# A two-layer graph network with expert layers: the first table normed on two engines, x loaded first, the edge ranges last, and layer 0's one-hot rows made by four instructions with ones in PSUM

## The chip, the cores and the metric

The kernel runs on one core of a Trainium2 chip. The metric is the device time of one execution in microseconds (us). The kernel before took 5493.79 us, the median of three runs (5488.26, 5493.79 and 5500.29). Its engines are TensorE (PE, with its weight loads as PEld), VectorE (DVE), ScalarE (ACT), GpSimd (POOL) and SyncE (SP, which issues most DMAs).

## The reference

There are 6250 nodes with 256 features each and 200000 edges, sorted by destination. Four residual layers follow each other, all in float32:

```python
edge_index = jnp.stack([src, dst])
x = x + _L0_gnn_ref(_layernorm(x, axis=-1), src, dst, edge_weight, L0_gnn_weight)
x = x + _L0_ffn_ref(_layernorm(x, axis=-1)[None], ...)[0]
x = x + _L1_gnn_ref(_layernorm(x, axis=-1), L1_gnn_W, L1_gnn_W_root, L1_gnn_bias, edge_index, edge_type_8)
x = x + _L1_ffn_ref(_layernorm(x, axis=-1)[None], ...)[0]
```

The first graph layer is the one that the change touches:

```python
def _layernorm(x, axis=-1, eps=1e-05):
    m = jnp.mean(x, axis=axis, keepdims=True)
    v = jnp.var(x, axis=axis, keepdims=True)
    return (x - m) / jnp.sqrt(v + eps)

msgs = x[edge_src] * edge_val[:, None]
agg = jax.ops.segment_sum(msgs, edge_dst, num_segments=x.shape[0])
return agg @ weight
```

The first expert layer routes all nodes to the same two of eight experts. The second graph layer takes a mean per edge type and multiplies by one matrix per type. The second expert layer picks two of eight experts for each node.

## The kernel before, in words

The nodes are 50 tiles of 128. The edges are padded to 392 groups of 512 (four times 128). The program has these stages:

1. **Start.** SP issues the loads: the destinations as rows (`dst_rows`, line 493), the nodes X in five chunks of ten tiles (line 496), then the edges' sources, destinations, types and weights, the types again in another layout, and some weights (lines 497 to 504). DVE takes the least and greatest destination of each group of edges from `dst_rows` (lines 987 and 988), which SP writes to memory and reads back as `tile_range` on one partition (line 509) and as `all_lo` on all partitions (line 510, shown as S<-range_dram, since `all_lo` lies in the buffer of S). For each chunk of X, DVE takes the statistics (lines 996 and 999), POOL the power -1/2 (line 444), and DVE norms the ten tiles into `acc` (line 1006). SP writes each normed chunk to `table0` in memory (line 516). DVE then makes the relative destinations `dst_rel` (line 1018), the step table `turns` (lines 1023 to 1035), the layer 1 indices (line 1039), eight arrays `hot` of edge types (line 1044) that SP writes out with a ring of two buffers (line 520), and clears `acc` (line 1047).
2. **Graph layer 0.** For every group, POOL issues four indirect DMAs (line 256), each of which gathers 128 rows of 1 KB from `table0` into `G`. Before the four it waits on the semaphore `added`, so that it is at most 8 groups ahead of DVE's adding (RINGS is 8), and on `idx`, the indices that ACT copied into `idx_slot` (line 272). ACT scales the gathered rows by the edges' weights (line 275). DVE makes the one-hot matrix S of the relative destinations, 128 edges by 4 times 128 nodes, with one instruction (line 286, helper `one_hot`), and eight columns of edge types beside the rows (line 299, `types`). PE multiplies S by the rows into PSUM (line 354), and DVE adds the product to `acc` (line 305). A group whose edges reach into a further tile is multiplied once more for it (`rel_node`, line 330). A turn is 8 groups; whenever the groups of two tiles are done, a step multiplies by the layer's weight and adds to X (lines 1053 to 1066).
3. **Middle.** The first expert layer and the table of the second graph layer, `table1`.
4. **Graph layer 1.** The same loop, with a `table1` of 51 MB, no scaling, and a one-hot that is made with four instructions of `scalar_tensor_tensor` (line 292), each of which multiplies the comparison by the inverse counts that PE has left in PSUM.
5. **End.** Nodes are sent to blocks by expert, multiplied, gathered back and combined (`combine`, line 1386 and on), then stored.

Each engine runs its own instruction stream in the order written, with semaphores between them; no scheduler orders them. SP's DMAs go into one queue in the order in which SP issues them. The element `rm` is another name for the buffer `var_eps`, and `dst_rows` lies in the first slots of `G`.

Of the kernel before, what the change touches and what calls it, by code (L numbers as in the profile page):

```python
# [5 lines left out]
P = 128  # L6
N = 6250
D = 256
# [8 lines left out]
CHUNKS = 5  # L17
CT = NT // CHUNKS
RINGS = (8, 8)
TURNS = NG // RINGS[1]  # L20
# [26 lines left out]
def gnn_ffn_two_layers(nc, x, src, dst, typ, wgt, dst_flat, typ_flat, W_gnn0, Wr, br, W1_0, b1_0, W2_0, b2_0,  # L47
# [12 lines left out]
    with ctx:  # L60
# [99 lines left out]
        with ExitStack() as last:  # L160
# [47 lines left out]

            "consts consts2 hot_ready range_all_in edges_in turns_ready range_ready range_out range_in table0_stats table0_rstd "
            "table0_normed table0_out "  # L210

# [18 lines left out]
        y_blk_out = [sem(f"y_blk_out{k}") for k in range(XR)]  # L230
        y_back = [[sem(f"y_back{n}_{k}") for k in range(YGR[n])] for n in range(2)]
        types_in = [sem(f"types_in{k}") for k in range(TYPE_RING)]
# [46 lines left out]
        def dve_turn(dve, layer, i):  # L279
# [3 lines left out]
            def one_hot(g, rel, slot, inverse_counts, ps):  # L283
                dve.drain()
                if layer == 0:
                    return nc.vector.tensor_tensor(  # L286
                        S[:, slot, :, :], iota[:, :].unsqueeze(1).to_broadcast([P, 4, P]),
                        rel(0, 4).unsqueeze(2).to_broadcast([P, 4, P]), ALU.is_equal)

                inverse_counts()  # L290
                for j in range(4):
                    last = nc.vector.scalar_tensor_tensor(  # L292
                        out=S[:, slot, j, :], in0=iota[:, :], scalar=rel(j, 1),
                        in1=ps[:, j * P:(j + 1) * P], op0=ALU.is_equal, op1=ALU.mult)
                return last
# [131 lines left out]
        def _(pool):  # L427
# [43 lines left out]
            for n, tiles in enumerate(SETS):  # L471
# [3 lines left out]
                for i, t in enumerate(tiles):  # L475
                    if i >= YGR[n]:

                        pool.wait_ge(s["o_ready"], t - YGR[n] + 1)
                    for c in range(2):
                        pool.indirect_dma_start(  # L480
                            yg[n][:, i % YGR[n], c, :], None, ybuf[n][:, :],
                            bass.IndirectOffsetOnAxis(ap=place[:, c, t:t + 1], axis=0),
                        ).then_inc(y_back[n][i % YGR[n]], 16)
                if n == 0:
# [4 lines left out]
        def _(sp):  # L489

            for r in range(4):
                sp.sem_inc(y_out[r], 16)
            sp.dma_start(dst_rows[:, :, :], dst_flat.rearrange("(a r c) -> r a c", a=4, c=GE)).then_inc(s["range_in"], 16)
            for c in range(CHUNKS):
                tiles = slice(c * CT, (c + 1) * CT)
                sp.dma_start(X[:, tiles, :], tiles_of(x)[:, tiles, :]).then_inc(x_in[c], 16)
            sp.dma_start(src_i[:, :], src).then_inc(s["edges_in"], 16)
            sp.dma_start(dst_i, dst).then_inc(s["edges_in"], 16)
# [5 lines left out]
            sp.dma_start(br_sb[:, :], br.rearrange("(a n) -> a n", a=1)).then_inc(s["gate_in"], 16)  # L504

            sp.wait_ge(s["range_ready"], 1)
            sp.dma_start(range_dram.rearrange("(a r) c -> r a c", a=4), range_i[:, :, :]).then_inc(s["range_out"], 16)
# [3 lines left out]
                         .to_broadcast([P, NG * 2])).then_inc(s["range_all_in"], 16)  # L511

            for c in range(CHUNKS):
                tiles = slice(c * CT, (c + 1) * CT)
                sp.wait_ge(s["table0_normed"], c + 1)
                sp.dma_start(tiles_of(table0)[:, tiles, :], acc[:, tiles, 0:D]).then_inc(s["table0_out"], 16)

# [107 lines left out]
        def _(act):  # L625

            act.wait_ge(s["edges_in"], 80)
            act_first_rows(0)

            act.wait_ge(s["turns_ready"], 1)  # L630
# [334 lines left out]
        def _(dve):  # L965
# [19 lines left out]

            dve.wait_ge(s["range_in"], 16)
            v.tensor_reduce(range_n[:, :, 0:1], dst_rows[:, :, :], AX.X, ALU.min)
            v.tensor_reduce(range_n[:, :, 1:2], dst_rows[:, :, :], AX.X, ALU.max)
            dve.drain()
            v.tensor_scalar(range_i[:, :, :], range_n[:, :, :], 7, None, ALU.arith_shift_right).then_inc(s["range_ready"], 1)  # L990

            for c in range(CHUNKS + 1):
# [10 lines left out]
                if c >= 1:  # L1003
                    dve.wait_ge(s["table0_rstd"], c)
                    for t in range((c - 1) * CT, c * CT):
                        v.tensor_scalar(acc[:, t, 0:D], X[:, t, :], mv[:, t, 0:1], rstd[:, t:t + 1],
                                        ALU.subtract, ALU.mult)
                    dve.drain().then_inc(s["table0_normed"], 1)

            dve.drain().then_inc(seg[0]["added"], RINGS[0])  # L1010
            dve.wait_ge(s["edges_in"], 80)
            v.tensor_copy(dst_rel[:, :], dst_i)
# [33 lines left out]
            dve.wait_ge(s["table0_out"], 16 * CHUNKS)  # L1046
            v.memset(acc[:, :, :], 0.0)
            dve.reg_mov(extra_dve, 0)
            with dve.Fori(0, NB) as b:
# [337 lines left out]
            def combine(n, t):  # L1387
                i = t - SETS[n].start
                dve.wait_ge(y_back[n][i % YGR[n]], 32 * (i // YGR[n] + 1))
                for c in range(2):  # L1390
# [71 lines left out]
```

## Time and profile before

| | |
|---|---|
| median of 3 runs | 5493.79 us |
| the profiled execution | 5495.17 us, span 5493.3 us |
| start of the first gather of layer 0 | 60.0 us |
| start of the last gather of layer 0 | 2068.67 us |
| gathers of layer 1, first and last start | 2919.07 us and 4883.01 us |
| busy over the span | PE 68%, DVE 35%, ACT 27%, POOL 59% |

The profile is of one execution. The span is what the hardware profiler saw between the first and the last instruction; the profiled execution's own time is 1.9 us longer. A row of the grouped view gives the busy time of its instructions, the mean of one, and the idle time of the engine before them with what ended it. `issue` there means that the engine waited for nothing that the profile shows.

### The profile page before, as it was taken

The page shows a single profiled execution, that of the slowest core. Times are in us where ns is not written, and L with a number is a line of the kernel's source. Part 1 is how long each engine was busy: PE and PEld are TensorE (multiplying, and loading weights), DVE is VectorE, ACT ScalarE, POOL GpSimd, SP SyncE. Part 2 cuts the span into 40 slices and gives each one's busy share as a digit, 9 for nine tenths or more (in the row PEclk, how much of TensorE's full clock was granted, in tenths as well). Part 3 has the DMA queues.
Part 4 walks back from the last instruction along what each step waited for, and adds up shares of the span by engine and source line. Part 5 has one row for each costly group of instructions (what it writes and reads, how often), then busy time and mean ns, then how long its engine had stood idle before and what let it go on. Part 6 is the DMA issues. An engine that isn't in the chain of part 4 may idle for free.

```text
span 5493.3 us, 67002 instructions
## 1 busy us (share of the span) xinstructions
PE 3733.9 (68%) x14536; PEld 2718.9 (49%) x14537; DVE 1907.6 (35%) x5629; ACT 1462.8 (27%) x3485; POOL 3255.2 (59%) x3403
## 2 busy tenths in 40 slices
PE   2656666566655666999996665666666665659994
PEld 1444444444444444666664444444444444438884
DVE  6333333333333332323222444443444444440022
ACT  2444444444444442232321111111110010002331
POOL 5777777777777770000005777777777777773023
PEclk9777768877778777999997877878777777769997
DMA  6333333333333332222223333333333333338785
GB/s 213 103 102 102 103 102 102 102 102 103 102 103 102 103 104 71 93 94 92 96 89 116 111 110 110 110 110 110 110 108 111 110 110 110 111 107 276 243 266 191
DMA packets 319603, 661.00 MB, mean 120 GB/s; under 512 B 69935, under 2 KB 162609, under 8 KB 319130
## 3 DMA queue, kind: packets, MB, share of 16 engines
q0 software_dynamic: 160720, 440.09, 27.9%
q1 hardware_dynamic: 158710, 219.25, 11.8%
q14 instruction: 144, 1.18, 0.1%
q8 instruction: 29, 0.48, 0.0%
HBM read 560.96 MB, written 117.77 MB: 124 GB/s over the span
## 4 chain that ended last, share of the span: by engine, by line
PE 37%; POOL 32%; issue 15%; DVE 5%; DVEq 4%; DMA 4%; ACT 3%; ACTq 1%; POOLq 1%; SPq 0%
POOL G L256 30%; PE bank L354 13%; PE bank L856 6%; PE bank L937 4%; PE bank L950 4%; PE bank L838 3%; PE bank L827 3%; DMA G<-table,idx_slot 3%; ACT G L275 1%; PE bank L770 1%; PE bank L782 1%; POOL xbuf L467 1%; POOL G L480 1%; DVE acc L305 1%; PE bank L348 1%
## 5 line engine op out<-in xcount | busy, mean ns | idle before, releaser
L256 POOL DMA_INDIRECT G<-table,idx_slot x3136 | 3017.7, 962 | 1002.9 <-issue 969.9
L354 PE MATMUL bank<-G,S 128*128 128x264 f32 (+1 forms) x7040 | 2197.6, 470 | 1414.5 <-ACT G L275 611.3
L354 PEld LDWEIGHTS bank<-G,S 128*128 128x128 f32 x7040 | 1563.1, 232 | 1924.2 <-issue 1412.9
L305 DVE TENSOR_TENSOR acc<-acc,bank 128x264 f32 (+1 forms) x880 | 374.2, 425 | 1587.9 <-PE bank L354 1556.9
L275 ACT ACTIVATE G<-G,w_e 128x256 f32<-128x256 f32 x1568 | 666.7, 496 | 0.0
L292 DVE SCALAR_TENSOR_TENSOR S<-iota,dst_rel,bank 128x128 f32<-128x128 f32 x1568 | 441.0, 343 | 316.8 <-issue 290.8
L453 POOL TENSOR_TENSOR ln_rs<-ln_ve,minus_half 128x2 f32<-128x2 f32 x50 | 34.9, 698 | 783.3 <-DVE ln_ve L1186 783.3
L272 ACT COPY idx_slot<-idx 128x4 int32 x392 | 73.2, 193 | 1523.8 <-DMA G<-table,idx_slot 1509.2
L856 PE MATMUL bank<-Wrel,hnT 128*128 128x512 f32 x800 | 353.6, 595 | 3.4 <-ACT Y L685 2.7
L272 ACT COPY idx_slot<-src_i 128x4 int32 x392 | 74.6, 190 | 834.6 <-DMA G<-table,idx_slot 833.9
L286 DVE TENSOR_TENSOR S<-iota,dst_rel 128x512 f32<-128x512 f32 x392 | 272.8, 696 | 64.4 <-issue 64.4
L348 PE MATMUL bank<-inv_room,qh 24*128 x1760 | 190.4, 241 | 87.5 <-issue 87.5
L856 PEld LDWEIGHTS bank<-Wrel,hnT 128*128 128x128 f32 x800 | 150.6, 191 | 173.9 <-issue 167.8
L348 PEld LDWEIGHTS bank<-inv_room,qh 24*128 24x128 bf16 x1760 | 114.4, 103 | 243.6 <-issue 243.6
L937 PE MATMUL bank<-G 128*128 128x256 f32 x1008 | 231.2, 383 | 4.1 <-DMA G<-in_W 3.0
L950 PE MATMUL bank<-wx,qh 128*128 128x256 f32 x1008 | 227.7, 379 | 0.0
L685 ACT COPY Y<-bank 128x512 f32<-128x512 f32 x200 | 117.2, 586 | 410.6 <-PE bank L856 404.8
L480 POOL DMA_INDIRECT wx<-ybuf,wx x48 | 45.4, 947 | 285.8 <-DMA ybuf<-S 187.5
L950 PEld LDWEIGHTS bank<-wx,qh 128*128 128x128 f32 x1008 | 191.5, 190 | 26.0
L937 PEld LDWEIGHTS bank<-G 128*128 128x128 f32 x1008 | 188.8, 192 | 28.4 <-issue 3.4
L1383 DVE TENSOR_TENSOR S<-bank,G 128x512 f32<-128x512 f32 x63 | 43.5, 691 | 421.5 <-PE bank L950 421.5
L838 PE MATMUL bank<-Wsel,hT 128*128 128x256 f32 x800 | 179.3, 382 | 12.8 <-ACT hT L670 12.8
(205 smaller groups left out, 2508.8 us busy)
## 6 DMA issues: line engine op xcount, KB each, us to landing
table<-Y SPq DMA_DIRECT2D x200, 256.0 KB, 2.1
G<-table,idx_slot POOLq DMA_INDIRECT x3136, 2.8
wx<-in_W SPq DMA_DIRECT2D x65, 512.0 KB, 5.8
G<-in_W SPq DMA_DIRECT2D x63, 512.0 KB, 6.7
G<-xbuf SPq DMA_DIRECT2D x63, 256.0 KB, 6.3
ybuf<-S SPq DMA_DIRECT2D x63, 256.0 KB, 6.1
qh<-hot_dram SPq DMA_DIRECT2D x588, 16.0 KB
G<-in_b SPq DMA_DIRECT2D x63, 128.0 KB, 4.9
```

The costliest lines, as they stand in the source:

```text
L256: pool.indirect_dma_start(G[:, k, j, 0:D], None, table[:, :], bass.IndirectOffsetOnAxis(ap=idx_slot[:, k, j:j + 1], axis=0),).then_inc(gat ...
L275: last = nc.scalar.activation(G0[:, k, j, 0:D], G0[:, k, j, 0:D], ACT.Copy, scale=w_e[:, bass.ds(g * 4 + j, 1)])
L286: return nc.vector.tensor_tensor(S[:, slot, :, :], iota[:, :].unsqueeze(1).to_broadcast([P, 4, P]), rel(0, 4).unsqueeze(2).to_broadcast([P ...
L292: last = nc.vector.scalar_tensor_tensor(out=S[:, slot, j, :], in0=iota[:, :], scalar=rel(j, 1), in1=ps[:, j * P:(j + 1) * P], op0=ALU.is_e ...
L305: return nc.vector.tensor_tensor(rows, rows, ps[:, 0:width], ALU.add)
L348: last = pe.matmul(ps[:, j * P:(j + 1) * P], TT[:, k // 2, k % 2 * 4 + j, :], invT[:, bass.ds(t * P, P)], start=True, stop=True)
L354: last = pe.matmul(ps[:, 0:width], S[:, slot, j, :], G[:, k, j, 0:width], start=(j == 0), stop=(j == 3))
L827: mm = pe.matmul(bank[1 + u % 2][:, v * TOK:(v + 1) * TOK], Wsel1[:, n, k, f * P:(f + 1) * P], h0T[:, k, :], start=(k == 0), stop=(k == KD ...
L838: mm = pe.matmul(bank[3][:, t * D:(t + 1) * D], hT[:, n, f, t * P:(t + 1) * P], Wsel2[:, n, f, :], start=(n == 0 and f == 0), stop=(n == 1 ...
L856: mm = pe.matmul(bank[4 + r % 2][:, :], hnT[:, k, t * P:(t + 1) * P], Wrel[:, k, r * 2 * D:(r + 1) * 2 * D], start=(k == 0), stop=(k == KD ...
L937: mm = pe.matmul(bank[2 + 2 * (j % 2) + u][:, v * TOK:(v + 1) * TOK], W1s[:, j % XR, k, f * P:(f + 1) * P], xT[:, j % 2, k, :], start=(k = ...
L950: mm = pe.matmul(bank[6 + j % 2][:, t * D:(t + 1) * D], qh[:, j % 2, f, t * P:(t + 1) * P], W2s[:, j % XR, f, :], start=(f == 0), stop=(f ...
```

## The change

There are four edits.

- **One-hot in layer 0.** The single `tensor_tensor` over 128x512 (both inputs in SBUF) is replaced by the four `scalar_tensor_tensor` of 128x128 that layer 1 uses. The second input is bank 7 of PSUM, whose first 128 columns hold ones, written once before the loop.
- **Norm of the first table.** Of each chunk's ten tiles DVE norms four (`CT_DVE`), and ACT norms six as `rstd * x + shift`, for which DVE makes `shift = -mean * rstd` first. SP waits for both engines before it writes a chunk.
- **Order of the start.** SP issues X ahead of `dst_rows`; the ranges are taken by DVE after the norm, and SP writes and reads them back after the five writes of the table. ACT's first indices wait for `src` alone (`src_in`), which used to be one of five loads on one semaphore.
- **Semaphores.** `y_back` of the two sets of the last stage share eight semaphores rather than having fourteen; the counts waited for are adjusted, and the order of the work is the same.

```diff
             def one_hot(g, rel, slot, inverse_counts, ps):
                 dve.drain()
-                if layer == 0:
-                    return nc.vector.tensor_tensor(
-                        S[:, slot, :, :], iota[:, :].unsqueeze(1).to_broadcast([P, 4, P]),
-                        rel(0, 4).unsqueeze(2).to_broadcast([P, 4, P]), ALU.is_equal)
-
-                inverse_counts()
+                if layer == 1:
+                    inverse_counts()
                 for j in range(4):
                     last = nc.vector.scalar_tensor_tensor(
                         out=S[:, slot, j, :], in0=iota[:, :], scalar=rel(j, 1),
-                        in1=ps[:, j * P:(j + 1) * P], op0=ALU.is_equal, op1=ALU.mult)
+                        in1=(bank[7][:, 0:P], ps[:, j * P:(j + 1) * P])[layer], op0=ALU.is_equal, op1=ALU.mult)
                 return last
...
-            sp.dma_start(dst_rows[:, :, :], dst_flat.rearrange("(a r c) -> r a c", a=4, c=GE)).then_inc(s["range_in"], 16)
             for c in range(CHUNKS):
                 tiles = slice(c * CT, (c + 1) * CT)
                 sp.dma_start(X[:, tiles, :], tiles_of(x)[:, tiles, :]).then_inc(x_in[c], 16)
-            sp.dma_start(src_i[:, :], src).then_inc(s["edges_in"], 16)
+            sp.dma_start(dst_rows[:, :, :], dst_flat.rearrange("(a r c) -> r a c", a=4, c=GE)).then_inc(s["range_in"], 16)
+            sp.dma_start(src_i[:, :], src).then_inc(s["src_in"], 16)
...
+            for c in range(CHUNKS):
+                tiles = slice(c * CT, (c + 1) * CT)
+                sp.wait_ge(s["table0_normed"], c + 1)
+                sp.wait_ge(s["table0_scaled"], c + 1)
+                sp.dma_start(tiles_of(table0)[:, tiles, :], acc[:, tiles, 0:D]).then_inc(s["table0_out"], 16)
+
             sp.wait_ge(s["range_ready"], 1)
...
-
-            for c in range(CHUNKS):
-                tiles = slice(c * CT, (c + 1) * CT)
-                sp.wait_ge(s["table0_normed"], c + 1)
-                sp.dma_start(tiles_of(table0)[:, tiles, :], acc[:, tiles, 0:D]).then_inc(s["table0_out"], 16)
...
-            act.wait_ge(s["edges_in"], 80)
+            for c in range(CHUNKS):
+
+                act.wait_ge(s["table0_shift"], c + 1)
+                for t in range(c * CT + CT_DVE, (c + 1) * CT):
+                    last = nc.scalar.activation(acc[:, t, 0:D], X[:, t, :], ACT.Identity, bias=rm[:, t:t + 1],
+                                                scale=rstd[:, t:t + 1])
+                last.then_inc(s["table0_scaled"], 1)
+
+            act.wait_ge(s["src_in"], 16)
             act_first_rows(0)
+            act.wait_ge(s["edges_in"], 64)
...
                 if c >= 1:
                     dve.wait_ge(s["table0_rstd"], c)
-                    for t in range((c - 1) * CT, c * CT):
+                    tiles = slice((c - 1) * CT, c * CT)
+                    v.scalar_tensor_tensor(out=rm[:, tiles], in0=mv[:, tiles, 0], scalar=-1.0, in1=rstd[:, tiles],
+                                           op0=ALU.mult, op1=ALU.mult).then_inc(s["table0_shift"], 1)
+                    for t in range((c - 1) * CT, (c - 1) * CT + CT_DVE):
                         v.tensor_scalar(acc[:, t, 0:D], X[:, t, :], mv[:, t, 0:1], rstd[:, t:t + 1],
                                         ALU.subtract, ALU.mult)
                     dve.drain().then_inc(s["table0_normed"], 1)
 
+            dve.wait_ge(s["range_in"], 16)
+            v.tensor_reduce(range_n[:, :, 0:1], dst_rows[:, :, :], AX.X, ALU.min)
...
             v.memset(acc[:, :, :], 0.0)
+            v.tensor_copy(bank[7][:, 0:P], ones[:, :])
```

The queue of SP at the program's start, from the last weight loads on, before the change (`S<-range_dram` is `all_lo`):

```order
L503 DMA Wr_sb<-in_Wr 128x2x8
L504 DMA br_sb<-in_br 1x8
L507 DMA range_dram<-range_i 98x4x2
L509 DMA tile_range<-range_dram 1x784
L510 DMA S<-range_dram 128x784
L516 DMA table<-acc 128x10x256 x5
L520 DMA hot_dram<-inv_room 128x1568 x8
```

After the change:

```order
L500 DMA Wr_sb<-in_Wr 128x2x8
L501 DMA br_sb<-in_br 1x8
L507 DMA table<-acc 128x10x256 x5
L510 DMA range_dram<-range_i 98x4x2
L512 DMA tile_range<-range_dram 1x784
L513 DMA S<-range_dram 128x784
L518 DMA hot_dram<-inv_room 128x1568 x8
```

The five writes of the table (`table<-acc`) moved from behind the ranges' way through memory to ahead of it. (The load of X ahead of `dst_rows` stands in the diff.)

DVE at the start, from the cast of the identity on, before the change:

```order
L983 CAST identb<-ident 128x128
L987 TENSOR_REDUCE range_n<-G 98x4
L988 TENSOR_REDUCE range_n<-G 98x4
L990 TENSOR_SCALAR range_i<-range_n 98x8
L996 BN_STATS x_stats<-wx 128x6 x10
L999 BN_AGGR mv<-x_stats 128x2 x10
```

After the change, at the end of the norm loop:

```order
L1007 SCALAR_TENSOR_TENSOR var_eps<-mv,rstd 128x10
L1010 TENSOR_SCALAR acc<-wx,mv,rstd 128x256 x4
L1015 TENSOR_REDUCE range_n<-G 98x4
L1016 TENSOR_REDUCE range_n<-G 98x4
L1018 TENSOR_SCALAR range_i<-range_n 98x8
L1023 CAST dst_rel<-wx 128x1568
L1025 CAST wx<-wx 128x1568
L1027 TENSOR_SCALAR S<-S 128x392
```

The two reductions over `dst_rows` and the shift stood ahead of the first statistics and now stand behind the last norm, of which DVE has four tiles instead of ten.

DVE at the start of a turn of layer 0, before the change (types for two groups, then the one-hot of the first):

```order
L299 ISA
L299 TENSOR_TENSOR G<-iota,wx 128x4x8
L299 ISA
L299 TENSOR_TENSOR G<-iota,wx 128x4x8
L286 ISA
L286 TENSOR_TENSOR S<-iota,dst_rel 128x512
```

After the change:

```order
L296 ISA
L296 TENSOR_TENSOR G<-iota,wx 128x4x8
L296 ISA
L296 TENSOR_TENSOR G<-iota,wx 128x4x8
L289 ISA
L289 SCALAR_TENSOR_TENSOR S<-iota,dst_rel,bank 128x128
L289 ISA
L289 SCALAR_TENSOR_TENSOR S<-iota,dst_rel,bank 128x128
```

Four instructions with a PSUM input (`bank`) stand where one over 128x512 stood; each has an address instruction (ISA) of its own.

## Rows read from the trace of the kernel before

**Rows 1.** The page: busy share of each engine, and POOL in 40 slices.
```profile
PE 3733.9 (68%) x14536; PEld 2718.9 (49%) x14537; DVE 1907.6 (35%) x5629; ACT 1462.8 (27%) x3485; POOL 3255.2 (59%) x3403
POOL 5777777777777770000005777777777777773023
```

**Rows 2.** Who POOL waited for, 100 to 2069 us: total, times, longest.
```profile
POOL G L256 <- issue: 455.5, 1495, 0.3
POOL G L256 <- DVE acc L305: 13.7, 45, 0.3
```

**Rows 3.** Engines over stretches; the last has groups 8 to 391 of layer 0.
```profile
core 0: us, PE busy (x) PEld busy (x) DVE busy (x) ACT busy (x) POOL busy (x), PEclk, DMA share, GB/s
6.00:24.00 18.00, 0.00 (x0) 0.00 (x0) 17.39 (x59) 0.00 (x0) 4.21 (x2) 1.00 1.10 349
24.00:34.50 10.50, 0.00 (x0) 0.00 (x0) 10.16 (x43) 0.00 (x0) 2.21 (x1) 1.00 1.02 411
34.50:39.00 4.50, 0.00 (x0) 0.00 (x0) 4.31 (x20) 0.86 (x8) 2.22 (x1) 1.00 0.08 7
39.00:58.50 19.50, 0.00 (x0) 0.00 (x0) 18.63 (x48) 0.00 (x0) 2.22 (x1) 1.00 1.02 357
106.00:2069.00 1963.00, 1185.48 (x3732) 850.02 (x3730) 631.02 (x1551) 829.73 (x2060) 1495.30 (x1536) 0.79 0.36 103
```

**Rows 4.** Line 256 alone, layer 1, groups 8 to 391: POOL busy, clock, DMA.
```profile
2959.00:4884.00 1925.00, 1455.09 (x1536) 0.78 0.39 110
```

**Rows 5.** Timeline, layer 0: start us, us, engine line op [idle before <-releaser].
```profile
95.75 0.43 DVE L305 TENSOR_TENSOR acc<-acc,bank 128x264 f32 x1 [3.33 <-PE bank L354]
96.45 0.69 DVE L286 TENSOR_TENSOR S<-iota,dst_rel 128x512 f32<-128x512 f32 x1 [0.16 <-issue]
96.61 1.35 POOL L256 DMA_INDIRECT G<-table,idx_slot  x1 [0.30 <-issue]
99.05 0.69 DVE L286 TENSOR_TENSOR S<-iota,dst_rel 128x512 f32<-128x512 f32 x1 [0.16 <-issue]
99.52 1.04 POOL L256 DMA_INDIRECT G<-table,idx_slot  x1 [0.30 <-issue]
105.96 0.95 POOL L256 DMA_INDIRECT G<-table,idx_slot  x1 [0.30 <-issue]
```

**Rows 6.** Timeline, layer 1: a one-hot across the start of a gather.
```profile
2980.29 1.12 DVE L292 SCALAR_TENSOR_TENSOR S<-iota,dst_rel,bank 128x128 f32<-128x128 f32 x4 [0.27 <-issue]
2980.46 0.94 POOL L256 DMA_INDIRECT G<-table,idx_slot  x1 [0.30 <-issue]
```

**Rows 7.** DVE by line and form, layer 0, 100 to 2069 us.
```profile
L286 DVE TENSOR_TENSOR S<-iota,dst_rel 128x512 f32<-128x512 f32 x388 | 270.0, 696 | 63.7 <-issue 63.7
L299 DVE TENSOR_TENSOR G<-iota,wx 128x32 f32<-128x32 f32 x387 | 72.9, 191 | 135.0 <-issue 135.0
L286 DVE TENSOR_TENSOR S<-iota,rel_node 128x512 f32<-128x512 f32 x48 | 33.2, 692 | 3.6
```

**Rows 8.** Timeline of the start.
```profile
10.75 3.36 DVE L996 BATCH_NORM_STATS2 x_stats<-wx 128x6 f32<-128x256 f32 x10
15.03 0.17 DVE L1002 TENSOR_SCALAR var_eps<-mv 128x10 f32<-128x10 f32 x1
42.88 6.75 DVE L1006 TENSOR_SCALAR acc<-wx,mv,rstd 128x256 f32<-128x256 f32 x20
37.24 0.35 SPq L510 DMA_DIRECT2D S<-range_dram  x1
51.79 0.36 DVE L1016 TENSOR_SCALAR S<-S 128x392 f32<-128x392 int32 x1
60.00 2.46 POOL L256 DMA_INDIRECT G<-table,idx_slot  x1 [14.73 <-issue]
```

**Rows 9.** What SP's queue waited for, 0 to 62 us, and an issue's landing (us).
```profile
SPq L509 <- DMA range_dram<-range_i: 11.5, 1, 11.5
S<-range_dram SPq DMA_DIRECT2D x1, 392.0 KB, 4.2
```

More of the change, by code:

```diff
@@ L18 @@
 CT = NT // CHUNKS
+CT_DVE = 4
 RINGS = (8, 8)
@@ L207, in gnn_ffn_two_layers @@
         s = {n: sem(n) for n in (
-            "consts consts2 hot_ready range_all_in edges_in turns_ready range_ready range_out range_in table0_stats table0_rstd "
-            "table0_normed table0_out "
+            "consts consts2 hot_ready range_all_in src_in edges_in turns_ready range_ready range_out range_in table0_stats table0_rstd "
+            "table0_shift table0_normed table0_scaled table0_out "
             "update_in gate_in agg_copied aggT_ps aggT_sb agg_ps x1_var x1_sd inv_ready invT_ps invT_sb "
@@ L230, in gnn_ffn_two_layers @@
         y_blk_out = [sem(f"y_blk_out{k}") for k in range(XR)]
-        y_back = [[sem(f"y_back{n}_{k}") for k in range(YGR[n])] for n in range(2)]
+        y_back = [sem(f"y_back{k}") for k in range(max(YGR))]
         types_in = [sem(f"types_in{k}") for k in range(TYPE_RING)]
@@ L482, in _ @@
                             bass.IndirectOffsetOnAxis(ap=place[:, c, t:t + 1], axis=0),
-                        ).then_inc(y_back[n][i % YGR[n]], 16)
+                        ).then_inc(y_back[i % YGR[n]], 16)
                 if n == 0:
@@ L984, in _ @@
             dve.drain().then_inc(s["consts2"], 1)
[L986 to L990, printed above, removed]
             for c in range(CHUNKS + 1):
@@ L1008, in _ @@
                     dve.drain().then_inc(s["table0_normed"], 1)
+            dve.wait_ge(s["range_in"], 16)
+            v.tensor_reduce(range_n[:, :, 0:1], dst_rows[:, :, :], AX.X, ALU.min)
+            v.tensor_reduce(range_n[:, :, 1:2], dst_rows[:, :, :], AX.X, ALU.max)
+            dve.drain()
+            v.tensor_scalar(range_i[:, :, :], range_n[:, :, :], 7, None, ALU.arith_shift_right).then_inc(s["range_ready"], 1)
             dve.drain().then_inc(seg[0]["added"], RINGS[0])
-            dve.wait_ge(s["edges_in"], 80)
+            dve.wait_ge(s["edges_in"], 64)
             v.tensor_copy(dst_rel[:, :], dst_i)
@@ L1388, in combine @@
                 i = t - SETS[n].start
-                dve.wait_ge(y_back[n][i % YGR[n]], 32 * (i // YGR[n] + 1))
+                earlier = len(range(i % YGR[0], len(SETS[0]), YGR[0])) if n == 1 and i % YGR[1] < YGR[0] else 0
+                dve.wait_ge(y_back[i % YGR[n]], 32 * (earlier + i // YGR[n] + 1))
                 for c in range(2):
```

## The prediction

> **What bounds the kernel now.** I read the page's busy shares first. PE leads with 68% and POOL has 59% [rows 1], but POOL's 40 slices show two long stretches at 7 tenths, which are the two graph layers. What ends last there is read from POOL's waits: in layer 0, from 100 to 2069 us, it waited 455.5 us in 1495 pieces for nothing that the profile shows, never longer than 0.3 us, and 13.7 us in 45 pieces of the same 0.3 us after DVE's adding [rows 2]. So it never really waits: it issues a gather, pauses 0.30 us, issues the next. PE is busy for 1185 of 1963 us in this stretch [rows 3]. Layer 0's length is the number of gathers times the length of one, and PE, ACT and DVE lie beside it.
>
> Next, what one gather takes. In layer 0 the 1536 gathers from the ninth group on (106 to 2069 us) are 1495.30 us of POOL's time, 973.5 ns each [rows 3]. The same 1536 in layer 1 are 1455.09 us, 947.3 ns each [rows 4]. The difference is 40.2 us, for the same instruction of the same line with the same pause behind it.
>
> The timeline shows where it comes from. A one-hot of DVE (line 286, 0.69 us) starts at 96.45 and runs to 97.14; the gather that starts inside it, at 96.61, takes 1.35 us; the one at 105.96, with nothing of this kind across its start, takes 0.95. The one-hot at 99.05 ends at 99.74, and the gather at 99.52 takes 1.04 [rows 5]. The excess over 0.947 follows the time from the gather's start to the one-hot's end, less some 0.14 us: 0.53 gives 0.40, 0.22 gives 0.09. I went through the timeline of all of layer 0 from 100 us on. Of 1540 gathers 172 are over 0.97 us, 42.8 us over in sum; 160 of these, with 41.4 us, have a line 286 running from before their start to 0.15 us behind it; line 1066, which also has two SBUF inputs, has 1.1 us. Line 299, 191 ns long [rows 7], delays none: whenever it crosses a start it is over before 0.14 us have passed. In layer 1 the same reading finds 341 gathers whose start lies under the four instructions of line 292, as at 2980.46, under a one-hot of 2980.29 to 2981.41, which takes 0.94 [rows 6]. None of the 341 is longer than 0.97 us.
>
> **The one-hot.** It goes from a form with two SBUF inputs that delays gathers to the form of line 292, with one input in PSUM, that does not. 436 instructions (388 and 48 [rows 7]) go, 1744 come. What the gathers get back is the difference of the two layers, 40.2, plus 2.2 us of small excess that layer 1 has from its own steps, less 1.4 us that stays in layer 0 (line 1066 and a copy): 41.0 us. As a check, 436 one-hots by the chance to lie across a start, (0.69 - 0.14) of a period of 1.28, by a mean of half of 0.55, are 51 us; the count of the timeline, 41.4, is the better figure since the places aren't random.
>
> The cost on DVE: a group's one-hot takes 1.12 us instead of 0.69 [rows 5, 6], 0.43 more. DVE is at 631 of 1963 us in layer 0 [rows 3], so its mean load goes to 631 + 436 x 0.43 = 818 us. The one-hot of a group is made ahead of the adding of the group before, and queued behind it are PE's product and that adding. It only matters where the pipeline drains, and the end of that is POOL's wait for `added`. I compared each group's adding with the start of the gathers eight groups later: the least distance in layer 0 is 9.8 us, at the first group (adding done at 96.18, gather at 105.96 [rows 5]), and next to it 9.9 at a step's end. 0.43 us at a turn's start, and twice that with a second tile, leave over 8 us. I take 0 for it. Bounds: 0 and, if each of 49 turns did wait for it, 49 x 0.43 = 21 us.
>
> A rule of the Trainium skill speaks against this edit. Its page "SBUF — State Buffer", section "Who interferes with whom", says that a `tensor_tensor` with two SBUF inputs takes only the read side of the port pair shared with GpSimd, that writing descriptors needs the write side, and that such an instruction was therefore not seen to stall DMAs (it marks this as inferred). By that sentence line 286 would cost the gathers nothing and this term would be 0. The 160 long gathers under it say otherwise. The same section's other rule, that two SBUF inputs contend with a GpSimd instruction that reads SBUF, would fit, as the gather reads `idx_slot` at its start; by this the term is as above.
>
> **The start.** Before, the loads ran at 349 GB/s and then 411 until 34.5 us, the queue was empty until 39 (7 GB/s), and the table's writes with `all_lo` ran at 357 GB/s until 58.5; the first gather started at 60.00 [rows 3, 8]. The writes had waited for the ranges' way through memory: SP sat 11.5 us on the write of the ranges [rows 9], which was queued behind the loads.
>
> After, DVE's work on a chunk is 4.5 us from the statistics' start to the variance's end (10.75 to 15.2), some 0.2 for the shift, taken as the variance's 0.17, and 4 x 0.34 = 1.4 for its tiles (20 take 6.75), 6.0 us instead of 7.9 [rows 8]. X is first in the queue, so its first chunk (1.3 MB at 349 GB/s, 3.8 us, from about 3 us) is there at 7 to 8 us instead of DVE's start at 10.75 [rows 8], and the fifth at about 23. The last norm ends at 38 to 40 us, instead of 49.6. ACT's norming of a tile isn't in the trace. I take DVE's 0.34 us, 2.0 us for the six tiles of a chunk, beside DVE's next statistics; at twice that the last chunk is ready at 42 us. So the chunks are ready before the queue is free for them: the loads still end at 34.5 us, and 6.55 MB at 357 GB/s take 18.3 us, to 52.8. With the same 1.5 us behind it the first gather starts at 54.3, 5.7 us sooner. Bounds: 4.5 (the gap alone) to 8.
>
> But the moved ranges now come last on the other path. DVE's reductions end near 44 us; their write is queued behind the table's, lands 2.5 us after 52.8 (before, the loads ended at 34.5 and SP went on at 37.0, just ahead of `all_lo` at 37.24 [rows 8]), and `all_lo` lands 4.2 us after its issue [rows 9]: 59.5 to 60.5 us. DVE's line 1016 waits for it and started at 51.79 before [rows 8], when `all_lo` had long been there. So everything behind it, the step table, the layer 1 indices, the eight `hot` arrays with their round trips and the clearing of `acc`, shifts by about 8.4 us. The first adding goes from 96.18 to 96.18 + 8.4 + 0.4 = 105.0. POOL, 5.7 us sooner, would want to start the ninth group at 105.96 - 5.7 = 100.3, and waits 4.8 us there. The ninth group starts at about 105.1, 0.9 us sooner than before. Of the gain at the first gather nearly all is given back. I take -1.
>
> **The rest.** The semaphores of the last stage change no order: 0. The copy of ones to PSUM is one 128x128 instruction in the shifted chain, 0.2 us. The middle, layer 1 and the end are not touched, and nothing of them reaches into layer 0: 0.
>
> **The sum.** -41.0 and -1 make -42 against the profiled execution's 5495.17, that is 5453.2. That execution was 1.4 us above the median of 5493.79, so against the runs it is 5451.8. I give 5452.
>
> **Rivals.**
> - The ranges land early enough, so that POOL's own start decides: if their small write doesn't wait for the table's, DVE's chain starts near where it did, the ninth group starts 5.7 us sooner and the time is 5494 - 41 - 5.7 = 5447. For it: nothing in the trace shows a small write passing; against: the 11.5 us of [rows 9].
> - The DVE chain is later than I think, because `all_lo` and the `hot` writes now share the DMA engines with the gathers, and DVE's two-input instructions run against POOL: each us goes straight to the end. 8 us more make 5460.
> - The one-hot isn't what lengthens the gathers, but something else of layer 0, such as its small table. Then only the start's 1 us remains: 5493. Against it: the excess follows the overlap gather by gather [rows 5]. (The first of the two rules of the Trainium skill's page "SBUF — State Buffer" would lead here.)
> - The slower side: the four instructions hold POOL off as the one did, since each still reads SBUF for `iota` and its scalar column. They last 1.12 us, so a gather's start is under one in 0.98 of 1.25 us, 436 x 0.78 = 342 times, by 0.49 us on the mean: 168 us in place of 41, and the time is 5493 + 127 = 5620. It is slower from the point at which a one-hot costs the gathers more than 42 / 436 = 0.10 us over what it does now. Against it stand the 341 gathers of layer 1 [rows 6].
>
> **How the numbers follow.** The forecast has 0.62, with a range of its own of 5447 to 5458. Ranges early 0.13, chain later 0.18, one-hot not the cause 0.04, slower 0.03. The terms' bounds (start -6 to +8, the one-hot 38 to 42, the runs' own spread of some 6 us about a median) give 5441 to 5463. What a measurement of this kernel can tell from no change is about 0.2%, 11 us. The forecast, the early and the late case are all faster by more than that (0.93), the third case is no change with a small part of a late one (0.04), and the last is slower (0.03).
>
> **What would show it.** In the profile after: the mean of a gather in layer 0 at about 948 ns; four instructions at 1.12 us for a one-hot, and no gather over 0.97 us under one; the first gather at 54 us; a wait of POOL for DVE's adding of about 5 us at the ninth group, which starts near 105; the last gather of layer 0 near 2027 instead of 2068.67. It would be wrong if the mean of a gather stays at 970 or more, if POOL waits for `added` at turns, or if the ninth group starts after 114 us.

## The result and the profile after

After the change the kernel takes 5461.03 us (median of 5 runs, 5455.86 to 5461.94) against 5491.46 for the kernel before beside it, a ratio of 0.9941 with a 95% interval of 0.9926 to 0.9955. That is 30 us less, where 42 were forecast: 5461 lies inside the stated range of 5441 to 5463 and outside the 5447 to 5458 that the forecast had for itself. The profiled execution took 5461.94 us with a span of 5460.1, 33.2 us less than the profiled one before; that one was itself some 4 us above its kernel's median.

Cut at the gathers' starts, the two profiled executions compare like this (us; the columns after the first two are the difference and what I had predicted for it):

| stretch | before | after | difference | predicted |
|---|---|---|---|---|
| program start to the ninth group's first gather | 105.96 | 106.80 | +0.8 | -1 |
| from there to the last gather of layer 0 | 1962.7 | 1922.1 | -40.6 | -41.0 |
| from there to the first gather of layer 1 | 850.4 | 856.1 | +5.7 | 0 |
| gathers of layer 1 | 1963.9 | 1965.0 | +1.1 | 0 |
| from the last gather to the end | 610.3 | 610.2 | -0.1 | 0 |

The grouped view of POOL over the same 1536 gathers (line 257 is line 256 of before), with the mean in ns after the busy time:

```profile
L257 POOL DMA_INDIRECT G<-table,idx_slot x1536 | 1454.6, 947 | 473.6 <-issue 451.5 <-DVE acc L302 21.5 <-ACT idx_slot L273 0.6
```

It was 1495.30 us before [rows 3] and is now what layer 1 had [rows 4]. The idle time in the row is the pause of 0.30 us after each gather, and one wait. The timeline shows a gather whose start lies under a one-hot that runs from 138.64 to 139.76:

```profile
138.64 1.12 DVE L289 SCALAR_TENSOR_TENSOR S<-iota,dst_rel,bank 128x128 f32<-128x128 f32 x4 [0.17 <-issue]
139.31 0.95 POOL L257 DMA_INDIRECT G<-table,idx_slot  x1 [0.30 <-issue]
```

Before, such a gather took 1.35 us [rows 5], and the longest 1.47. Counted as in the prediction (the one-hot runs from before the gather's start to more than 0.15 us behind it), 336 gathers of layer 0 start under one of the new one-hots, and none is longer than 0.97 us. The same count finds 183 in the kernel before, of which 160 are longer.

POOL's waits now have one long entry:

```profile
POOL G L257 <- issue: 452.1, 1484, 0.3
POOL G L257 <- DVE acc L302: 21.5, 52, 5.2
```

The 5.2 us are at the ninth group. The timeline of the start:

```profile
7.32 3.36 DVE L997 BATCH_NORM_STATS2 x_stats<-wx 128x6 f32<-128x256 f32 x10 [4.48 <-DMA wx<-in_x]
36.32 1.38 DVE L1010 TENSOR_SCALAR acc<-wx,mv,rstd 128x256 f32<-128x256 f32 x4
46.37 3.63 SPq L510 DMA_DIRECT2D range_dram<-range_i  x1
55.72 0.35 SPq L513 DMA_DIRECT2D S<-range_dram  x1
56.41 1.18 POOL L257 DMA_INDIRECT G<-table,idx_slot  x1 [20.21 <-issue]
59.90 0.37 DVE L1027 TENSOR_SCALAR S<-S 128x392 f32<-128x392 int32 x1 [15.19 <-DMA S<-range_dram]
105.49 0.43 DVE L302 TENSOR_TENSOR acc<-acc,bank 128x264 f32 x1 [2.88 <-PE bank L351]
106.80 0.95 POOL L257 DMA_INDIRECT G<-table,idx_slot  x1 [5.19 <-DVE acc L302]
```

Read from the bottom: the ninth group waits for the first adding, which ends at 105.92 instead of 96.18 [rows 5]; behind that is DVE's chain from 59.90, which began at 51.79 before [rows 8]; DVE stood 15.19 us idle ahead of it for `all_lo`, which SP issued at 55.72, behind the writes of the table. The first gather is 3.6 us sooner, and POOL gives that back. The queue has no gap any more; from 34.5 to 39 us its share of the DMA engines was 0.08 [rows 3] and is 1.06:

```profile
34.50:39.00 4.50, 0.00 (x0) 0.00 (x0) 3.50 (x9) 4.50 (x10) 1.70 (x1) 1.00 1.06 378
```

What I hadn't seen coming is on DVE, between the last two steps of layer 0. The timeline of DVE before:

```profile
2089.30 0.48 DVE L1066 SCALAR_TENSOR_TENSOR wx<-wx,rstd 128x256 f32<-128x256 f32 x1 [0.17 <-issue]
2091.65 0.43 DVE L1053 COPY aggS<-acc 128x512 f32 x1 [1.87 <-issue]
```

and after:

```profile
2049.55 0.48 DVE L1078 SCALAR_TENSOR_TENSOR wx<-wx,rstd 128x256 f32<-128x256 f32 x1 [0.16 <-issue]
2058.89 0.43 DVE L1065 COPY aggS<-acc 128x512 f32 x1 [8.86 <-issue]
```

DVE has nothing to wait for that the profile shows, and stands still for 8.86 us rather than 1.87. POOL has issued its last gather of the layer by then, so nothing hides it. The table of DMA queues has a row `instruction`, which I read as packets that bring program code to the engines. From 100 us to the last adding of layer 0 it says, before:

```profile
q14 instruction: 1, 0.01, 0.0%
```

After (packets, MB, share of the DMA engines):

```profile
q14 instruction: 117, 0.96, 0.2%
```

Five more packets lie between 2040 and 2065 us, four of them inside the standstill. The table doesn't name the engine that they are for. A like standstill is in front of the first group after the other steps. The long gaps ahead of `types` are 48: the 25 that follow an adding are 1.8 to 1.9 us in both kernels, and the 23 that follow a step went from 3.5 us to 8.0 to 8.9, so that all 48 sum to 240 us instead of 126. There POOL's lead of eight groups hides it, all but once: the least distance between a group's adding and the gather that waits for it, 9.8 us before, fell to nothing at 1870.01, where POOL waits for 1.05 us:

```profile
1870.01 0.94 POOL L257 DMA_INDIRECT G<-table,idx_slot  x1 [1.05 <-DVE acc L302]
```

### The profile page after: what moved, and what is told of

Its sections match the earlier page's. It is cut to its first block, busy times and chain, and to the rows that moved or that the text cites. A ratio compares the mean times of both kernels' runs of the same rounds, so it can differ in the third digit from the quotient of the medians.

```text
span 5460.1 us, 69510 instructions
## 1 busy us (share of the span) xinstructions
PE 3704.2 (68%) x14536; PEld 2692.4 (49%) x14537; DVE 2094.3 (38%) x6925; ACT 1475.7 (27%) x3515; POOL 3212.0 (59%) x3403
## 4 chain that ended last, share of the span: by engine, by line
PE 39%; POOL 27%; issue 16%; DVE 6%; DVEq 5%; DMA 4%; ACT 2%; POOLq 1%; SPq 0%; ACTq 0%
POOL G L257 26%; PE bank L351 15%; PE bank L863 6%; PE bank L957 4%; PE bank L944 4%; PE bank L845 3%; PE bank L834 3%; DMA G<-table,idx_slot 2%; PE bank L789 1%; DVE S L289 1%; PE bank L777 1%; DVEq L241 1%; POOL xbuf L464 1%; POOL G L477 1%; DVE acc L302 1%
## 5 line engine op out<-in xcount | busy, mean ns | idle before, releaser
L257 POOL DMA_INDIRECT G<-table,idx_slot x3136 | 2974.9, 949 | 1015.6 <-issue 976.8
L351 PE MATMUL bank<-G,S 128*128 128x264 f32 (+1 forms) x7040 | 2163.4, 463 | 1402.0 <-DVE S L289 1002.0
L351 PEld LDWEIGHTS bank<-G,S 128*128 128x128 f32 x7040 | 1535.2, 228 | 1903.5 <-issue 1466.5
L289 DVE SCALAR_TENSOR_TENSOR S<-iota,dst_rel,bank 128x128 f32<-128x128 f32 x3136 | 880.5, 343 | 312.5 <-issue 285.0
L834 PE MATMUL bank<-h0T,wx 128*128 128x256 f32 x800 | 180.2, 384 | 1.4 <-ACT h0T L669 1.4
```

The lines of the kernel that those rows point to most:

```text
L257: pool.indirect_dma_start(G[:, k, j, 0:D], None, table[:, :], bass.IndirectOffsetOnAxis(ap=idx_slot[:, k, j:j + 1], axis=0),).then_inc(gat ...
L289: last = nc.vector.scalar_tensor_tensor(out=S[:, slot, j, :], in0=iota[:, :], scalar=rel(j, 1), in1=(bank[7][:, 0:P], ps[:, j * P:(j + 1) ...
L351: last = pe.matmul(ps[:, 0:width], S[:, slot, j, :], G[:, k, j, 0:width], start=(j == 0), stop=(j == 3))
L834: mm = pe.matmul(bank[1 + u % 2][:, v * TOK:(v + 1) * TOK], Wsel1[:, n, k, f * P:(f + 1) * P], h0T[:, k, :], start=(k == 0), stop=(k == KD ...
```

## The experiments

All times are medians of 5 or more runs; each ratio is to the kernel before, run beside it on the same chip. The experiments ran on three chips, on which the kernel before had medians of 5492.27 us (x1_start, x2_onehot, x4_iota and x6_pad), 5499.11 (x3_sbuf, x5_early and x7_shift) and 5489.16 (the last four), so kernels of different chips are compared by their ratios.

### The start alone, and the one-hot alone

`x1_start` is the change with the old one-hot:

```diff
-                if layer == 1:
-                    inverse_counts()
-                for j in range(4):
-                    last = nc.vector.scalar_tensor_tensor(... in1=(bank[7][:, 0:P], ...)[layer] ...)
+                if layer == 0:
+                    return nc.vector.tensor_tensor(S[:, slot, :, :], iota[:, :].unsqueeze(1)..., rel(0, 4)..., ALU.is_equal)
...
-            v.tensor_copy(bank[7][:, 0:P], ones[:, :])
```

> The change with layer 0's one-hot left as it was: only the start is new. Theory (of the 33 us between the two profiled executions the gathers of layer 0 gave 40.6 and the start none): the first gather near 56.4 us, POOL waits some 4.5 us at the ninth group, whose first gather starts near 106.2 (before 105.96, after the change 106.80); a gather of layer 0 has a mean of 973 ns; time within 3 us of the kernel before (5488 to 5495). Rival (the start's earlier first gather is worth its own 3.6 us or more): ninth group near 102, time 5487 or less and 4 us under before.

Measured: 5495.27 us, ratio 1.0007 (0.9998 to 1.0016). The first gather starts at 56.11, POOL waits 3.52 us at the ninth group, which starts at 105.81, and the mean gather is 974 ns. The new start is worth nothing that can be told, as expected.

`x2_onehot` is the kernel before with only the new one-hot:

```diff
+            v.tensor_copy(bank[7][:, 0:P], ones[:, :])
...
-                    return nc.vector.tensor_tensor(...)
+                for j in range(4):
+                    last = nc.vector.scalar_tensor_tensor(... in1=(bank[7][:, 0:P], ...)[layer] ...)
```

> The kernel before with only the one-hot of layer 0 changed. Theory: mean of a gather of layer 0 948 ns, ninth group at 105.9 without a wait, last gather of layer 0 40.5 us sooner than before; of this some 6 us given back at the last step of layer 0, where DVE stands still for about 8.9 us (1.9 before) while instructions are fetched; time 33 to 36 us under before, 5456 to 5459, and 1 to 3 us under the whole change. Rival (the fetch comes from the start's changes, not from the one-hot's added instructions): the gap before the last step stays 1.9 us and the time is 40 us under before, 5451.

Measured: 5451.95 us, ratio 0.9923 (0.9909 to 0.9936), 40 us under before. The gathers are as expected, 947 ns, but the gap before the last step is 1.93 us, and over the whole program there are 35 instruction packets where the change has 155. The rival hit the time to 1 us. My theory was wrong as stated: the instructions that the one-hot adds don't bring the fetch by themselves.

### What holds a gather off

`x4_iota` goes back to one instruction over 128x512 and moves its other input to PSUM:

```diff
-            v.tensor_copy(bank[7][:, 0:P], ones[:, :])
+            v.tensor_copy(bank[7][:, 0:P], iota[:, :])
...
+                if layer == 0:
+                    return nc.vector.tensor_tensor(
+                        S[:, slot, :, :], bank[7][:, 0:P].unsqueeze(1).to_broadcast([P, 4, P]),
+                        rel(0, 4).unsqueeze(2).to_broadcast([P, 4, P]), ALU.is_equal)
```

> The whole change, but the one-hot of layer 0 is a single tensor_tensor over 128x512 again, with iota read from PSUM in place of SBUF. Theory (a DVE instruction with two SBUF inputs holds off a gather's start, one with a PSUM input does not, whatever its form; the gaps at turns come from the number of instructions): the single instruction takes about 0.70 us, no gather over 0.97 us under it, mean of a gather 948 ns; turn gaps after a step back to 3.5 us from 8.3 and the last step's gap to 1.9 from 8.9; time 6 to 8 us under the whole change, 5453 to 5455. Rival (the form tensor_tensor is what delays): mean 973 ns and 5493.

Measured: 5450.64 us, some 3 us under what was expected, ratio 0.9923 (0.9910 to 0.9937). There are 34 instruction packets, and the last step's gap is 2.01 us. The grouped view of its DVE:

```profile
L287 DVE TENSOR_TENSOR S<-bank,dst_rel 128x512 f32<-128x512 f32 x392 | 271.3, 692 | 64.3 <-issue 64.3
```

The instruction has the form and the length of before's [rows 7], and a gather under it is not late, as the timeline shows at 248.20:

```profile
248.20 0.69 DVE L287 TENSOR_TENSOR S<-bank,dst_rel 128x512 f32<-128x512 f32 x1 [0.16 <-issue]
248.59 0.95 POOL L257 DMA_INDIRECT G<-table,idx_slot  x1 [0.30 <-issue]
```

By the count above 180 gathers start under it and none is over 0.97 us, where before 160 of 183 were. So it is not the form that delays.

`x3_sbuf` is the converse: the change, with the ones read from SBUF.

```diff
-                        in1=(bank[7][:, 0:P], ps[:, j * P:(j + 1) * P])[layer], op0=ALU.is_equal, op1=ALU.mult)
+                        in1=(ones[:, :], ps[:, j * P:(j + 1) * P])[layer], op0=ALU.is_equal, op1=ALU.mult)
```

> The whole change with the second input of layer 0's four instructions read from ones in SBUF instead of PSUM; form, count and place of the instructions are the same. Theory (the second SBUF input is what holds off the start of a gather): gathers that start under the four are late again. If POOL gets in between two of the four, the excess is up to 0.15 us each, some 342 times, 25 to 35 us in sum and 5485 to 5497; if it must wait for the end of all four, a mean of 0.49 us, 168 us in sum and 5620 to 5635. I lean to the second, since they follow each other without a gap. Rival (where the second input lies doesn't matter, the four-instruction form is what helped): 948 ns a gather and 5461.

Measured: 5485.25 us, ratio 0.9973 (0.9961 to 0.9984), 0.3 points above the change's. 168 of 344 gathers that start under a one-hot are over 0.97 us again, now late by 0.09 us on the mean, 16 us in sum, and the mean gather is 957 ns:

```profile
139.82 1.14 DVE L289 SCALAR_TENSOR_TENSOR S<-iota,dst_rel,ones 128x128 f32<-128x128 f32 x4 [0.16 <-issue]
139.93 1.05 POOL L257 DMA_INDIRECT G<-table,idx_slot  x1 [0.30 <-issue]
```

Theory and rival part clearly: the place of the second input decides. Of my two sizes the smaller was right, though I had leaned to the larger, and its 25 to 35 us were about twice too large. That 5485 lies at the end of its 5485 to 5497 is luck, as this chip was slower for the kernel before too. The gather at 139.93 is 0.10 us late; had it waited for the end of the four at 140.96, it would be some 0.9 us late. So POOL gets in between two of the four. The rule of the Trainium skill's page "SBUF — State Buffer" (section "Who interferes with whom"), that an instruction with two SBUF inputs contends with a GpSimd instruction that reads SBUF, agrees with x3_sbuf and x4_iota. Its remark that a `tensor_tensor` was not seen to stall DMAs, which it calls inferred, doesn't hold for this indirect DMA: the 160 late gathers of before took 41.4 us more.

### What makes the standstills

`x6_pad` is x4_iota with nine one-element writes per group, which give DVE's loop of layer 0 the length that it has after the change (234 instructions from the load of the turns to the step's first copy; 162 in before and in x4_iota):

```diff
+                    if layer == 0:
+                        for n_ in range(9):
+                            nc.vector.memset(pad_t[:, n_:n_ + 1], 0.0)
```

> x4_iota with nine more tiny DVE instructions (memset of one element) per group of layer 0, so that DVE's loop over steps has exactly as many instructions as after the change (234 from the load of turns to the step's first copy, 162 before). Theory: gathers stay at 948 ns, but the gaps after a step return to about 8.3 us and the last step's to about 8.9; time 6 to 8 us above x4_iota, as after the change (5460). Rival (the gaps come from the address registers or the four-instruction form, not from the length of the loop): gaps stay 3.5 and 1.9, time as x4_iota.

Measured: 5457.28 us, ratio 0.9933 (0.9920 to 0.9947), 6.6 us above x4_iota on the same chip, with no run of the one among those of the other. 155 packets again, 48 gaps of 238 us in sum, and the last step's copy:

```profile
2057.92 0.43 DVE L1073 COPY aggS<-acc 128x512 f32 x1 [9.23 <-issue]
```

So length matters, whatever the instructions are. But x2_onehot has the same 234 and no fetch. What differs is where the loop lies: 186 instructions precede the first load of the turns there, 161 in the change, which took 30 norms off DVE and put 5 shifts on. `x7_shift` puts 25 instructions in front, where DVE waits for x:

```diff
+            for n_ in range(25):
+                v.memset(gt[:, n_ // 8, n_ % 8:n_ % 8 + 1], 0.0)
             v.tensor_copy(identb[:, :], ident[:, :])
```

> The whole change with 25 tiny DVE instructions (memset of one element) more at the program's start, where DVE waits for x and they cost nothing. They put DVE's loop of layer 0 where it lay in x2_onehot: 186 instructions ahead of the first load of turns instead of 161. Nothing else differs from the change. Theory (DVE's instructions are fetched again in each round of a loop when it is both long and unluckily placed): instruction DMAs fall from 155 packets to about 35, the gap after a step from 8.3 to 3.5 us, the last step's from 8.9 to 1.9; ninth group still near 106; time 6 to 8 us under the change, 5452 to 5455. Rival (something of the new start itself, such as ACT's share, makes the gaps): 155 packets, gaps as in the change, 5461.

Measured: 5461.44 us, ratio 0.9931 (0.9917 to 0.9944). The kernel before took 5499.11 us on that chip, so the time in us missed, and the ratio alone doesn't part it from the change's 0.9941. The mechanism held: 35 packets, 48 gaps of 128 us in sum, and

```profile
2054.43 0.43 DVE L1067 COPY aggS<-acc 128x512 f32 x1 [1.94 <-issue]
```

From the copy of the last step but one to that of the last it takes 11.1 us, and 18.4 after the change. Both kernels ran again side by side, for the price:

> The change itself once more, on the same chip as the three kernels sent with it, so that differences of a few us can be told. Expected: 30 us under before, near 0.9943 of it.

> x7_shift (the change with 25 instructions more ahead of the loop, so that nothing is fetched in the loop) on the same chip as the change. Theory (the fetch at the last step of layer 0 is on the path): 6 to 8 us under the change. Rival (the gaps are hidden): within 2 us of it.

Measured: 5459.10 us (5456.92 to 5461.43), ratio 0.9945 (0.9932 to 0.9959), for the change, and 5454.38 (5451.21 to 5462.11), ratio 0.9934 (0.9921 to 0.9948), for x7_again. The medians are 4.7 us apart, where 6 to 8 were expected; the same stretch between the two copies takes 19.3 and 11.3 us. The runs of x7_again spread over 11 us, and its profiled run is the slowest of them, so the 4.7 are uncertain; the 8 us of the stretch are not. All profiled executions agree in this: from the last gather of layer 0 to the first of layer 1 the four that fetch in layer 0 (the change, after_again, x3_sbuf, x6_pad) take 856.1 to 858.2 us, and the nine that don't take 845.9 to 851.2.

The page "Runtime: NRT & Kernel Launch" of the Trainium skill, section "Instruction fetch mechanics", has a mechanism that is of this kind: an engine holds two blocks of instructions, and a taken branch to a target outside them must fetch before it goes on. By it a loop fits or doesn't by its length and by where it lies against the blocks, and the runs agree in that. The size of a block, which the page gives as 256 instructions, can't be checked here, as my counts leave out waits.

### The start put right, and the best version

`x5_early` is x4_iota with the ranges ahead of the last chunk's norm and their way through memory between the table's writes:

```diff
+                if c == CHUNKS - 1:
+                    dve.wait_ge(s["range_in"], 16)
+                    v.tensor_reduce(range_n[:, :, 0:1], dst_rows[:, :, :], AX.X, ALU.min)
...
+            for c in range(3):
+                store_chunk(c)
             sp.wait_ge(s["range_ready"], 1)
             sp.dma_start(range_dram..., range_i[:, :, :]).then_inc(s["range_out"], 16)
+            store_chunk(3)
             sp.wait_ge(s["range_out"], 16)
...
+            store_chunk(4)
```

> x4_iota (the change with a single one-hot instruction that reads iota from PSUM) with the ranges taken by DVE ahead of the norm of the last chunk, and written and read back by SP between the table's third, fourth and fifth write, rather than after the fifth. Theory (in the new start DVE's chain behind the ranges' way through memory sets the ninth group, not the first gather): all_lo there near 51 us instead of 59.9, first adding near 97 instead of 105, first gather near 57, POOL doesn't wait at the ninth group, which starts near 101 instead of 106; time 4 to 5 us under x4_iota, 5445 to 5447. Rival (the DMAs of the start set both): first adding stays at 104 or more and the time is that of x4_iota.

Measured: 5459.93 us, ratio 0.9928 (0.9914 to 0.9941), no better than x4_iota's 0.9923. Half of it came: `all_lo` is there at 54.46 us, the first adding ends at 99.07 rather than 105.15, and POOL doesn't wait at the ninth group.

```profile
54.46 0.36 DVE L1034 TENSOR_SCALAR S<-S 128x392 f32<-128x392 int32 x1 [10.75 <-DMA S<-range_dram]
59.01 2.20 POOL L257 DMA_INDIRECT G<-table,idx_slot  x1 [22.91 <-issue]
104.84 0.94 POOL L257 DMA_INDIRECT G<-table,idx_slot  x1 [0.30 <-issue]
```

But SP issues the table's fifth write only at 50.47, after the ranges' write has landed and both reads are issued; the first gather moves from 56.58 to 59.01 and the ninth group starts at 104.84, 1.2 us sooner than x4_iota's, where 5 were expected.

Beside after_again and x7_again ran the one-hot alone once more, and the version to which the runs point, the start of before with x4_iota's one-hot:

> x2_onehot (the one-hot alone on the start of before) on the same chip. Theory (the new start brings the ninth group 1 to 2 us later, not sooner): 1 to 3 us under x7_again, 8 to 10 us under the change. Rival (the new start gains): above x7_again.

> The version that the runs point to: the start of before, and in layer 0 one tensor_tensor with iota read from PSUM. No gather delayed under a one-hot, DVE's loop short (162 instructions), ninth group near 105 without a wait. Theory: 8 to 11 us under the change, 40 to 43 us under before, and within 2 us of x2_again, as DVE's shorter one-hot is off the path. Rival (DVE's load in layer 0 still matters): 3 us or more under x2_again.

```diff
-                        S[:, slot, :, :], iota[:, :].unsqueeze(1).to_broadcast([P, 4, P]),
+                        S[:, slot, :, :], bank[7][:, 0:P].unsqueeze(1).to_broadcast([P, 4, P]),
...
+            v.tensor_copy(bank[7][:, 0:P], iota[:, :])
```

Measured: x2_again 5452.01 us (5449.82 to 5454.05), ratio 0.9930 (0.9917 to 0.9944); x9_old_iota 5450.81 us (5449.57 to 5452.45), ratio 0.9929 (0.9916 to 0.9943). Both beat the change by 7 to 8 us on the same chip, and their runs don't overlap with its; 8 us or more were expected. The two are 1.2 us apart, so DVE's load in layer 0 doesn't matter. One line of difference and one copy give the kernel before the whole gain of the change and more. x2_again against x7_again, the same one-hot in a loop without fetch on the old and on the new start, has 2.4 us for the old start; the ninth group begins at 104.25 there and at 107.50 with the new one.

## Why the prediction was right, and where it fell short

**The one-hot** (predicted -41.0, measured -40.6). The difference between the two layers' gathers, gather by gather laid to the one-hots that run across their starts, was the right reading. x3_sbuf and x4_iota show its cause: both inputs of the one-hot lay in SBUF. The prediction changed form and place at once and couldn't tell which of the two helps; it is the place. The price of the rival in which the four instructions hold POOL off (168 us) was badly sized: even with two SBUF inputs they cost 16, since POOL gets in between them.

**The start** (predicted -1, measured +0.8). The mechanism came out as worked: earlier gather, later chain, a wait at the ninth group of 5.2 us where I had 4.8. The first gather came at 56.4 rather than 54.3. The DMA engines' share fell to 0.33 at 53 us, where I had the queue's end at 52.8, but the last of the table's writes landed only at 55.2, and POOL started 1.2 us behind it, as before (58.8 and 60.0). It cost nothing, as the ninth group had to wait anyway. (ACT's norm of a tile took 0.59 us where I had 0.34; its last began at 39.5, well ahead of the fifth write at 42.71.) There the 1.8 us between forecast and measurement are in two parts: the first adding ended at 105.92 where I had 105.0, and the gather started 0.88 us behind it, where I had 0.1. In x4_iota it is 0.88 too (105.15 to 106.03). x1_start shows no gain within its interval.

**"Nothing of them reaches into layer 0: 0"** is the step that failed, by +5.7 us between the last gather of layer 0 and the first of layer 1, of which the gap in front of the last step's copy is 7.0. I counted the added instructions by their duration (0.43 us a group) and gave no thought to their number, nor to where the loop comes to lie when the new start takes 25 instructions off DVE's stream; x6_pad, x2_onehot and x7_shift show that it takes both. **The cost on DVE** failed with it in the same way: I left over 8 us of distance to POOL's wait, and it went to zero once, for a wait of 1.05 us less the usual 0.3. The +1.1 us of layer 1, where POOL waits 4.29 us at one place instead of 2.22, lies within what the kernels here show without any cause (1962.9 to 1968.9 us).

**The size in all.** That the time lies in the stated range is in part luck. It is where my second rival had it (5460), but not by that rival's way, a chain at the start 8 us later: the first adding was 0.9 us late. The upper end of the range was also too low by its own terms: 3 us from the one-hot, 9 from the start and 6 of spread on 5452 make 5470, not 5463. In the profiled executions -33.2 stands against -42: 1.8 from the start, 5.7 from the fetch, 1.1 from layer 1. In the medians it is -30.4; the rest is that the profiled execution of before lay above its median of 5 runs, which I had put at 1.4 us and which was 3.7, and the one of after 0.9 above its own.

## What to carry to other kernels

Where POOL issues indirect DMAs back to back, look at the gathers that are longer than the rest and at what DVE runs across their starts. Here one input moved from SBUF to PSUM freed them, and no other form of instruction was needed. Instructions added to a loop that branches are counted by number too, and so are those taken away ahead of it, and the DMA table's row of instruction packets is the place to look. A load moved ahead in a queue moves all others back: follow the second path, not only the one that was meant.

## What the hardware showed that I had not expected

- DVE's loop of 234 instructions was fetched again with each step at one place in the program and not 25 instructions further on: 117 packets against 2 in layer 0, 8.9 us against 1.9 of standstill. A loop of 162 did not fetch at either place in layer 0. In the rest of the program, from 2100 us on, the kernel before has 139 packets, mostly in layer 1's loop, and the change 28; there the fetch lies beside the gathers and costs nothing that shows: the gathers of layer 1 take 1963.9 us with 115 packets in the kernel before and 1963.1 with 8 in x1_start.
- A `tensor_tensor` over 128x512 takes 692 ns with its first input in PSUM and 696 with both in SBUF.
- Four instructions in a row with two SBUF inputs, 1.14 us together, delay gathers far less (16 us in sum) than a single one of 0.69 us (41 us), as POOL gets in between two of them.
- Only the start of a gather is open to this. In the kernel before, 210 gathers have a one-hot with two SBUF inputs that starts more than 0.14 us behind their own start and none across it; their mean is 946 ns and none is over 970.
